# Attention and mixture-of-experts layer on eight cores: eight PSUM banks for the first pair's projections, projection parts ahead of a chunk's first AV, four row buffers and grouped roots in the tail

## What was changed

The first pair's projections go round all eight banks. In the iteration with a chunk's first AV, the projection parts stand ahead of the AV, those of the next two iterations with them, and the first AV waits for the first of the two copies only. `evict_x1T` comes first in ScalarE's loop. The first shared weights `wg` and `wu` are loaded after the last AV instead of after the last scaling; `K_p` moves to where they land, so that `avs` and `rcp` lie clear of them. In the tail, gathered rows have four pairs of buffers, the last quarter's weight loads are issued after the fourth, sixth and eighth row pairs instead of all after the second, and the layernorm's roots are taken for four or two rows at once, with no row finished in unit 30 and four in unit 31 (seven rows in both before).

```diff
 def parts_before(i):
+    if i % KT in (3, 4):
+        i += 5 - i % KT
     return min(len(PARTS), i * len(PARTS) // (QCN * KT - 10))
...
-    yg = al("yg", [128, 2, 2, D], F32)
+    yg01 = al("yg01", [128, 2, 2, D], F32)
...
+    nc.sbuf_base = spare[3]
+    yg2 = [al("yg20", [128, D], F32)]
+    nc.sbuf_base = slot_base[0] + 8192
+    yg2.append(al("yg21", [128, D], F32))
+    nc.sbuf_base = slot_base[7] + 8192
+    yg3 = [al("yg30", [128, D], F32), bob_s]
+    yg = [[yg01[:, 0, k, :] for k in range(2)], [yg01[:, 1, k, :] for k in range(2)],
+          [b[:] for b in yg2], [b[:] for b in yg3]]
     nc.sbuf_base = b0
+    K_p = al("K_p", [128, 2, N], BF16)
     avs = al("avs", [128, 2, QW], F32)
     rcp = al("rcp", [128, QW], F32)
-    K_p = al("K_p", [128, 2, N], BF16)
...
+    def proj_bank(n):
+        return pb[n % 8] if n < NG else pb[6 + n % 2]
...
-            bank = pb[6 + n % 2]
+            bank = proj_bank(n)
             if part == 0:
-                if n >= 2:
+                if n >= 8 and hp == 0:
+                    t.wait_ge(proj_copied, n - 7)
+                elif hp > 0:
                     t.wait_ge(proj_copied, n - 1)
...
+            if it % KT == 2:
+                next_projections()
             if it >= 2:
...
                 if ka == 0 and ia > 0:
-                    t.wait_ge(avs_set, 2 * (ia // KT))
+                    t.wait_ge(avs_set, 2 * (ia // KT) - 1)
                 t.matmul(pb[4][:], V_p[:, pa, ka, 0:128], es[:, ia % ESN, 0:512],
                          start=(ka == 0), stop=(ka == KT - 1))
+                if ka == 0 and ia > 0:
+                    t.wait_ge(avs_set, 2 * (ia // KT))
                 t.matmul(pb[5][:], V_p[:, pa, ka, 64:192], es[:, ia % ESN, 512:1024],
...
+            if it % KT != 2:
+                next_projections()
...
         def combine(i):
-            v.wait_ge(yg_in[i % 2], 32 * (i // 2 + 1))
+            v.wait_ge(yg_in[i % 4], 32 * (i // 4 + 1))
...
         for i in range(NT + 3):
+            if i >= 3:
+                evict_x1T(i - 3)
             if i < NT:
                 s.wait_ge(st_set, i + 1)
...
-            if i >= 3:
-                evict_x1T(i - 3)
...
+        def roots(a, b):
+            s.wait_ge(fst_set, b)
+            s.activation(out=lnv[:, a:b], in_=mv[:, a:b, 1], func=AF.Ln, bias=eps_s[:]).then_inc(fln_set, 1)
+            s.activation(out=nmean[:, a:b], in_=mv[:, a:b, 0], func=AF.Copy, scale=-1.0).then_inc(fln_set, 1)
+            s.wait_ge(fln_set, fln_count[b] - 1)
+            s.activation(out=rstd[:, a:b], in_=lnv[:, a:b], func=AF.Exp, scale=-0.5).then_inc(frs_set, 1)
+            s.wait_ge(fln_set, fln_count[b])
+            s.wait_ge(frs_set, fln_count[b] // 2)
+            for i in range(a, b):
+                s.activation(out=shift[:, i:i + 1], in_=nmean[:, i:i + 1], func=AF.Copy,
+                             scale=rstd[:, i:i + 1]).then_inc(shift_set, 1)
+
         def finish(i):
-            s.wait_ge(fst_set, i + 1)
...
+            s.wait_ge(shift_set, i + 1)
             if i >= 2:
                 s.wait_ge(store_out[i % 2], 16 * (i // 2))
...
-        for u in range(UA, SH_UNITS):
-            for fsub in range(4):
-                shared_silu_step(u * 4 + fsub)
-                if u >= SH_UNITS - 2 and fsub > 0:
-                    finish((u - SH_UNITS + 2) * 4 + fsub - 1)
-                if u == SH_UNITS - 1 and fsub == 0:
-                    finish(3)
-        for i in range(7, NT):
-            finish(i)
+        for i in range(SA, (SH_UNITS - 1) * 4):
+            shared_silu_step(i)
+        shared_silu_step((SH_UNITS - 1) * 4)
+        roots(0, 4)
+        shared_silu_step((SH_UNITS - 1) * 4 + 1)
+        finish(0)
+        shared_silu_step((SH_UNITS - 1) * 4 + 2)
+        finish(1)
+        finish(2)
+        shared_silu_step((SH_UNITS - 1) * 4 + 3)
+        finish(3)
+        for a, b in ((4, 8), (8, 12), (12, 14), (14, 16)):
+            roots(a, b)
+            for i in range(a, b):
+                finish(i)
...
-        g.wait_ge(attn_set, 2 * PAIRS * QCN)
+        g.wait_ge(av_done, ITER)
...
+            if fq == 0:
+                g.wait_ge(attn_set, 2 * PAIRS * QCN)
             g.dma_start(out=wd[par][:], in_=sdt[:, 4 * fq:4 * fq + 4, :]).then_inc(wd_in[par], 16)
...
         for i in range(NT):
-            if i >= 2:
-                g.wait_ge(f_set, 2 * (i - 1))
+            if i >= 4:
+                g.wait_ge(f_set, 2 * (i - 3))
...
-            if i == 1:
+            if i == 3:
                 g.dma_start(out=wg2[1][:], in_=sgt[:, :, (FA + 1) * 512:]).then_inc(wg2_in[1], 16)
+            if i == 5:
                 g.dma_start(out=wu2[1][:], in_=sut[:, :, (FA + 1) * 512:]).then_inc(wu2_in[1], 16)
+            if i == 7:
                 g.dma_start(out=wd2[1][:], in_=sdt[:, 4 * (FA + 1):, :]).then_inc(wd2_in[1], 16)
```

More of the change, by code:

```diff
@@ L253, in build_nc @@
     pin_step = sem("pin_step")
-    yg_in = [sem(f"yg_in{i}") for i in range(2)]
+    yg_in = [sem(f"yg_in{i}") for i in range(4)]
     x1td_out = sem("x1td_out")
@@ L259, in build_nc @@
         sem("f_set"), sem("fst_set"), sem("fbn_set"), sem("fln_set"), sem("frs_set"), sem("fo_set"))
+    shift_set = sem("shift_set")
     store_out = [sem(f"store_out{i}") for i in range(2)]
@@ L320, in tensor_program, with next_projections @@
                              start=True, stop=True).then_inc(s_done, 1)
+            def next_projections():
+                if it < ITER and hp + 1 < PAIRS:
+                    i = it % (QCN * KT)
+                    if i == 0:
+                        t.wait_ge(wqkv_in[(hp + 1) % 2], 16 * ((hp + 1) // 2 + 1))
+                    for j, part in PARTS[parts_before(i):parts_before(i + 1)]:
+                        project(hp + 1, j, part)
+            if it % KT == 2:
+                next_projections()
             if it >= 2:
@@ L820, in combine @@
         def combine(i):
-            v.wait_ge(yg_in[i % 2], 32 * (i // 2 + 1))
+            v.wait_ge(yg_in[i % 4], 32 * (i // 4 + 1))
             v.wait_ge(o_added, (UA - TCN + i // 4 + (TCN + 1 if i % 4 == 3 else 1)) * 8)
-            v.scalar_tensor_tensor(out=acc[:, i, :], in0=yg[:, i % 2, 0, :], scalar=vecs[:, 9, i:i + 1],
+            v.scalar_tensor_tensor(out=acc[:, i, :], in0=yg[i % 4][0], scalar=vecs[:, 9, i:i + 1],
                                    in1=acc[:, i, :], op0=ALU.mult, op1=ALU.add).then_inc(f_set, 1)
             v.wait_ge(f_set, 2 * i + 1)
-            v.scalar_tensor_tensor(out=acc[:, i, :], in0=yg[:, i % 2, 1, :], scalar=vecs[:, 10, i:i + 1],
+            v.scalar_tensor_tensor(out=acc[:, i, :], in0=yg[i % 4][1], scalar=vecs[:, 10, i:i + 1],
                                    in1=acc[:, i, :], op0=ALU.mult, op1=ALU.add).then_inc(f_set, 1)
@@ L932, in scalar_program @@
         evict_tile(TILES - 1)
-        def finish(i):
-            s.wait_ge(fst_set, i + 1)
[L935 to L942, removed]
+        def roots(a, b):
[9 more added lines that the diff above has]
+                             scale=rstd[:, i:i + 1]).then_inc(shift_set, 1)
+        def finish(i):
+            s.wait_ge(shift_set, i + 1)
             if i >= 2:
@@ L946, in finish @@
                          bias=shift[:, i:i + 1]).then_inc(fo_set, 1)
+        fln_count = {4: 2, 8: 4, 12: 6, 14: 8, 16: 10}
         s.wait_ge(ck_done, NCK)
-        for u in range(UA, SH_UNITS):
-            for fsub in range(4):
-                shared_silu_step(u * 4 + fsub)
-                if u >= SH_UNITS - 2 and fsub > 0:
-                    finish((u - SH_UNITS + 2) * 4 + fsub - 1)
-                if u == SH_UNITS - 1 and fsub == 0:
-                    finish(3)
-        for i in range(7, NT):
-            finish(i)
+        for i in range(SA, (SH_UNITS - 1) * 4):
[13 more added lines that the diff above has]
+                finish(i)
     def gpsimd_program(g):
@@ L1077, in gpsimd_program @@
         for i in range(NT):
-            if i >= 2:
-                g.wait_ge(f_set, 2 * (i - 1))
+            if i >= 4:
+                g.wait_ge(f_set, 2 * (i - 3))
             for k in range(2):
-                g.indirect_dma_start(out=yg[:, i % 2, k, :], out_offset=None, in_=ybuf,
-                                     in_offset=bass.IndirectOffsetOnAxis(slot_i[:, k, i:i + 1], 0)).then_inc(yg_in[i % 2], 16)
-            if i == 1:
+                g.indirect_dma_start(out=yg[i % 4][k], out_offset=None, in_=ybuf,
+                                     in_offset=bass.IndirectOffsetOnAxis(slot_i[:, k, i:i + 1], 0)).then_inc(yg_in[i % 4], 16)
+            if i == 3:
                 g.dma_start(out=wg2[1][:], in_=sgt[:, :, (FA + 1) * 512:]).then_inc(wg2_in[1], 16)
+            if i == 5:
                 g.dma_start(out=wu2[1][:], in_=sut[:, :, (FA + 1) * 512:]).then_inc(wu2_in[1], 16)
+            if i == 7:
                 g.dma_start(out=wd2[1][:], in_=sdt[:, 4 * (FA + 1):, :]).then_inc(wd2_in[1], 16)
```

## What the kernel has to compute

```python
# x: (4, 4096, 1024); 16 heads of 64; DFF 4096; 7 routed experts, top 2, and a shared one
def attn(x):
    qkv = (x @ Wqkv.T + bqkv).reshape(b, n, 16, -1).transpose(0, 2, 1, 3)
    q, k, v = split(qkv, 3, axis=-1)
    a = softmax(einsum('bhqd,bhkd->bhqk', q, k) / 8)
    return merge_heads(einsum('bhqk,bhkd->bhqd', a, v)) @ Wo.T + bo

def ffn(x):
    def swiglu(g, u, d): return silu(x @ g.T) * (x @ u.T) @ d.T
    out = swiglu(shared_gate, shared_up, shared_down)
    top_vals, top_idx = top_k(softmax(x @ router_w.T), 2)      # values scaled to sum 1
    for e in range(7):
        out += combine[:, e:e + 1] * swiglu(routed_gate[e], routed_up[e], routed_down[e])
    return out

x = layernorm(x + attn(x))
x = layernorm(x + ffn(x))
```

## The kernel as it stood

| | before |
|---|---|
| time, median of 3 runs | 4032.81 us (4023.87 to 4641.05) |
| the profiled execution: its own time, and its span | 4024.67 us, 4023.1 us |
| spans of the cores | 3997.9 to 4023.1 us |
| TensorE busy | 3817.7 us (95%) |
| ScalarE busy | 1499.6 us |
| VectorE busy | 1236.3 us |
| GpSimd busy | 568.9 us |

### One profiled run, no edit

The page is one execution under the profiler, slowest core; times in us unless marked ns, Lnnn a source line. Parts: engine busy times, 40 slices in busy tenths (PEclk is TensorE's granted clock), DMA queues, the critical chain, the costliest instruction groups (busy, mean ns, idle before and its releaser), DMA issues.

```text
span 4023.1 us, 65567 instructions; the slowest of 8 cores (3997.9 to 4023.1 us)
## 1 busy us (share of the span) xinstructions
PE 3817.7 (95%) x25026; PEld 2177.1 (54%) x25026; DVE 1236.3 (31%) x1829; ACT 1499.6 (37%) x1724; POOL 568.9 (14%) x634
## 2 busy tenths in 40 slices
PE   6999999999998896999999999999999999999987
PEld 3333333333322442444677777777777777777633
DVE  3444344344435632334211111111111111111165
ACT  2899889889898310111011111111111111111105
POOL 1000000000013003000112221112111121111130
PEclk9999999999999997999999999999999999999998
DMA  9999999997067875995789889798897987977762
GB/s 156 110 113 116 110 114 108 111 107 80 1 130 85 153 99 71 125 129 107 219 294 282 293 268 297 262 280 298 263 296 266 280 296 257 313 251 263 228 181 84
DMA packets 105867, 753.91 MB, mean 187 GB/s; under 512 B 19120, under 2 KB 39632, under 8 KB 59600
## 3 DMA queue, kind: packets, MB, share of 16 engines
q0 software_dynamic: 89744, 705.11, 77.8%
q1 hardware_dynamic: 15824, 44.62, 3.0%
HBM read 1069.78 MB, written 183.02 MB: 311 GB/s over the span
## 4 chain that ended last, share of the span: by engine, by line
PE 81%; DMA 6%; ACT 4%; DVE 3%; issue 3%; another core or an unknown queue 2%; POOL 1%; SPq 0%; DVEq 0%; ACTq 0%; POOLq 0%
PE pb L478 29%; PE pb L456 14%; PE pb L327 7%; PE ps L318 7%; PE pb L329 5%; PE pb L418 4%; PE pb L300 4%; PE pb L391 4%; PE pb L396 4%; ACT es L873 3%; PE pb L296 3%; DMA ring<-wbf,widx 2%; DMA wu<-sut 1%; DMA x1d<-x1b 1%
## 5 line engine op out<-in xcount | busy, mean ns | idle before, releaser
L478 PE MATMUL pb<-xgT,ring 128*128 128x256 bf16 x11264 | 1287.0, 273 | 6.3 <-DMA ring<-wbf,widx 2.9
L478 PEld LDWEIGHTS pb<-xgT,ring 128*128 128x128 bf16 x11264 | 1100.8, 98 | 205.1 <-issue 9.3
L873 ACT ACTIVATE es<-ps,nm_s 128x1024 bf16<-128x1024 f32 x1024 | 1095.3, 1123 | 112.0 <-PE ps L318 102.9
L928 ACT ACTIVATE s1r<-pb 128x512 bf16<-128x512 f32 x352 | 210.1, 597 | 1582.2 <-PE pb L478 1419.9
L813 DVE TENSOR_TENSOR hr<-s1r,pb 128x512 bf16<-128x512 bf16 x352 | 242.1, 688 | 1523.6 <-PE pb L478 1519.1
L456 PE MATMUL pb<-ring,hr 128*128 128x512 bf16 x2816 | 665.1, 379 | 0.0
L1061 POOL DMA_INDIRECT ring<-wbf,widx x286 | 269.7, 943 | 1259.5 <-PE pb L456 1140.9
L327 PE MATMUL pb<-es,V_p 128*128 128x512 bf16 x1024 | 399.1, 390 | 31.9 <-DVE avs L551 31.4
L318 PE MATMUL ps<-q_p,K_p 64*128 64x512 bf16 x2048 | 399.9, 386 | 20.6 <-ACT es L873 6.7
L456 PEld LDWEIGHTS pb<-ring,hr 128*128 128x128 bf16 x2816 | 275.5, 98 | 257.4
L329 PE MATMUL pb<-es,V_p 128*128 128x512 bf16 x1024 | 388.5, 379 | 0.0
(11 more groups left out here) (151 smaller groups left out, 1888.7 us busy)
## 6 DMA issues: line engine op xcount, KB each, us to landing
wbf<-wtab POOLq DMA_DIRECT2D x91, 1536.0 KB, 42.4
ybuf<-ystage SPq DMA_DIRECT2D x44, 512.0 KB
xT<-xt_in POOLq DMA_DIRECT2D x8, 1024.0 KB, 37.8
acc<-xq POOLq DMA_DIRECT2D x16, 512.0 KB, 12.2
wg<-sgt POOLq DMA_DIRECT2D x8, 1024.0 KB, 22.9
wu<-sut POOLq DMA_DIRECT2D x8, 1024.0 KB, 46.6
wd<-sdt POOLq DMA_DIRECT2D x8, 1024.0 KB, 48.0
out<-outb SPq DMA_DIRECT2D x16, 512.0 KB, 2.7
```

What stands on the lines that cost most here:

```text
L478: mm = t.matmul(pb[2 * part + s % 2][:, fb * 256:(fb + 1) * 256], ring[ring_slot(k)][:, w0:w0 + 128], xgT[:, tl % 2, kc, :], start=(kc == ...
L873: s.activation(out=es[:, it % ESN, :], in_=ps[it % 2][:], func=AF.Exp, scale=0.125, bias=nm_s[:, hp % 2:hp % 2 + 1]).then_inc(exp_done, 1)
```

## On the chip

Change in run time: -1.5%.

| | before | after |
|---|---|---|
| undisturbed runs | 4023.87 to 4035.86 us | 3958.07 to 4000.03 us, median 3962.13 |
| ratio of the two | | 0.9845, 95% interval 0.9804 to 0.9887 |
| the profiled execution: its own time, and its span | 4024.67, 4023.1 us | 3961.62, 3960.1 us |
| spans of the cores | 3997.9 to 4023.1 us | 3920.4 to 3960.1 us |

The change makes the kernel 1.55% faster. The medians over all ten runs each, 4153.84 and 3962.71 us, are not compared: six of the ten runs before (4122.8 us and more) and one after (4603.28 us, granted clock 0.81 to 0.82 on four cores and 0.99 on the others) were disturbed.

The account below looks back on a forecast made before the run. TensorE was taken to bound the kernel nearly everywhere the change acts. Terms 24 + 10 + 8 + 3 + 12 + 5 = 62 us, taken as 52 from 4032.8, gave 3980 us, range 3950 to 4008.

Parts of the forecast that it names:

- The wait on `avs` at a chunk's first AV: Attention, seven pairs with projections: parts ahead of the first AV and needing one copy cover 27 waits, saving 24 us.
- Wait on `wu`: Shared weights: starting wg and wu at the last AV saves one of three waits, 10 of 24.7 us.
- `evict_x1T` first: Transposes after attention: evicting x1T ahead of the statistics' root takes away 8 of the 13.9 us wait.
- Eight banks for the first pair: First pair's projections: x chunks arrive hardly faster than they are used, so eight banks give 3 us, not 10.
- Gathered rows in the tail: Tail: weight loads moved behind four row pairs no longer hold up gathers, the largest part of the adds' waits, 12 us.
- Grouped roots: Last stretch, TensorE busy 36.2 of 63 us: fewer silu and root switches on ScalarE give 5 us.
- Ten microseconds taken off the sum of 62: Whole kernel: some gains surface as later waits, ScalarE in attention having little slack, so 52 us is taken.
- The way to the other side: Attention and tail: ScalarE starved 0.7 us in 28 chunks, unit 28 stalled, finishes piled up at the end, giving 4050 us.

## Review

### Why the prediction was off in the size of the gain

The main cause of the measured 63 us (4024.67 to 3961.62 in the profiled executions, ratio 0.9845) is waits of TensorE taken away in two stages: 28.5 us in the tail of eight shared units (gathers of routed rows no longer stuck behind weight loads, and ScalarE's silus no longer held up by table loads), and 23.2 us at the attention chunks' first AV. Another 15 us are small differences in the other stages, some within their scatter. The forecast of 3980 us (3950 to 4008) was on the right side and its range holds the 3962 us measured. It expected 1.3% and 1.55% was measured; its time is 18 us too long. Two terms of the tail were mis-sized and a discount was taken that nothing called for. The sum of its six terms, 62 us, comes near the 66.9 us of the stage table partly by luck: two terms too small by 6.8 and 6.2 us stand against two too large by 4.5 and 2.3.

- **The wait on `avs` at a chunk's first AV, forecast 24 us.** Held: the stretch fell by 23.2 us, and with the parts in front and the finer wait as the only edits by 23.6. The parts of projection in front do most of it; with only the finer wait and no parts in front the stretch fell by 5.6 us. ScalarE did not take over: its idle time on S matmuls fell from 102.9 to 83.0 us, so there was slack for more.
- **Wait on `wu`, forecast 10 us.** Held in size, by luck in part: units 0 to 23 fell by 9.3 us, and by 6.6 in a kernel with only the eight banks, the earlier x1T eviction and the earlier loads; 6.1 of it are in units 3 and 4, where the next quarter's weights were late. None of the three waits in the 24.7 us stood ahead of the first shared unit, whose weights were now loaded earlier: 7.6 us stood ahead of unit 4, 12.9 ahead of unit 8 and 4.2 in the tail. Kernels with no edit there scattered by 3 us either way, and one with only the attention edits had half or more of these 6.1 us too, so the cause of this term is not fully settled. The long wait, ahead of unit 8, stayed: 37.6 us on the profiled core after.
- **`evict_x1T` first, forecast 8 us of a 13.9 us wait.** Too large: 3.5 us off the output projection and transposes (4.1 in the kernel with only the eight banks, this eviction and the earlier loads). The transposes then wait for the copy that feeds them, 12.9 us, where before they waited 13.9 us for the eviction and 2.6 for the copy. The term took the row for the eviction's own wait, but it names only the one of two things that came last.
- **Eight banks for the first pair, forecast 3 us.** 0.7 us. The reason given, that the x chunks arrive hardly faster than they are used (DMA share 1.04), was right and stronger than priced: 8.1 us of waits on the chunks behind the first stand where 0.8 us of them and 9.4 us of waits on evictions (3.1, 2.7, 2.7 and 0.9 us, a row each) had stood.
- **Gathered rows in the tail, forecast 12 us. This is the step that missed most.** Alone, four row buffers and the later loads took 18.8 us off the tail. The mechanism was named rightly, row gathers stuck behind three weight loads: with the loads put back in their old place in the changed kernel the tail is 15.0 us longer. The four buffers with the loads in their old place gained 2.3 us over two, which is within scatter. The size was taken from one DMA of the chain (15.25 us, cut to 12), a gather of the third row pair, which was issued behind the loads. It should have been read from the units: unit 25 took 42.4 us and 26 to 28 took 22.2 to 23.5, where an unhindered one takes 20.7, so 28 us were to be had in them. Nor was it the largest part of TensorE's 53.9 us of waits on VectorE's adds: 22.1 of them were one wait in shared unit 6, outside the tail, and the longest in the tail was 14.6. The Trainium skill, in "DMA: Bandwidth & Descriptors", section "Two DMAs through the same engine are not ordered", says that within one queue of one DMA engine descriptors start in order but are pipelined. The trace is in keeping with it: a gather issued right behind the loads landed after 28.24 us where one issued ahead of them (before) took 5.44.
- **Grouped roots, forecast 5 us.** As the only edit they took 11.2 us off the tail, 9.3 of it in its last two units. The forecast did not price the silu and root switches one by one and saw only the last 63 us. Its count of rows behind the last silu is one short: thirteen instead of ten, not twelve instead of nine. Ten of 13 table loads at 1.28 us go, and with them the pace of one silu per 5.68 us against TensorE's 3.45. The Trainium skill, in "ScalarE: Activation LUTs", section "What ACT_TABLE_LOAD costs", gives about 1283 ns for the load, which the trace confirms, and about 1380 ns more for a drain; here a silu starts 0.01 us behind its load and the load 0.02 us behind the row, so the switch costs 1.3 us and the measurement decides.
- **Ten microseconds taken off the sum of 62 for waits that come up elsewhere.** Not seen. Four kernels with one part each (attention; row buffers and later loads; grouped roots; all the rest) gave 23.6, 18.8, 11.2 and 11.5 us, 65.1 in all; the whole change took 66.3 us off the sum of the stage medians (4013.2 to 3946.9). The parts act in stages that follow one another, and no part is seen to give another's gain back. The agreement to 1.2 us is closer than the scatter of a single stage, some 3 us.
- **The way to the other side (ScalarE starved 0.7 us a chunk, unit 28 stalled by late loads, rows piled up at the end).** None happened: ScalarE waits less in sum (its longest single wait grew from 1.7 to 2.1 us), unit 28 takes 20.8 us instead of 23.5, and after the last down matmul 15.4 us remain instead of 15.6.

Two costs are left in the tail. Unit 31 takes 36.5 us where 27.6 would be unhindered: VectorE takes the statistics of five rows before the adds that free the banks for the last down matmuls. The timeline after shows the first and the last of the five, then the adds and the matmuls:

```profile
3931.07 0.21 DVE L861 BATCH_NORM_AGGREGATE mv<-bst 128x2 f32<-128x12 f32 x1
...
3937.58 0.21 DVE L861 BATCH_NORM_AGGREGATE mv<-bst 128x2 f32<-128x12 f32 x1
3937.82 2.48 DVE L781 TENSOR_TENSOR acc<-acc,pb 128x512 f32<-128x512 f32 x4
...
3938.66 6.29 PE L442 MATMUL pb<-wd,hbuf 128*128 128x512 bf16 x16 [6.36 <-DVE acc L781]
```

Unit 26 takes 27.9 us instead of 20.7 (35.4 on the profiled core), and 20.7 in the kernel with the loads in their old place. In the chain of waits after, the seventh row pair, issued right behind the second of the three loads, lands after 27.71 us and holds up the unit's down part, so the loads seem still to delay a gather, only a later one. No kernel with the loads placed later still was run.

```profile
3786.84 27.71 DMA yg<-ybuf,slot_i
3814.71 1.30 DVE acc L847
3818.73 6.51 PE pb L442 x16
```

### What to carry to other kernels

When a small, urgent transfer and large, patient ones are issued by one engine to one queue, order them by when their data is needed; more buffers do not replace that. Here four buffers with the loads early gained 2.3 us over two, within scatter, and moving the loads then gained 15.0; whether two buffers with later loads would have done is not known. A short wait that returns at every chunk can be hidden by independent work put in front of it, provided that the engine it feeds has idle time (the finer wait alone gave a quarter of the gain). Price a stage by its units against its unhindered unit, not by one link of the chain.

### What the runs showed that was not expected

- The largest wait that is left in the shared units of the profiled core is ahead of unit 8, and the change does not touch it. GpSimd issues the list scatters one after another (0.97 us each) before the next weight load, which then takes 36 us to land. The chain of waits after:

```profile
1503.57 3.57 DMA list_s<-slot_d
1507.24 0.51 issue
1507.77 0.50 POOL wg L1038
1508.27 0.42 issue
1508.69 36.41 DMA wu<-sut
1545.34 3.57 PE pb L415 x8
```

- On cores 4 to 7 there is a long wait in unit 6, which took 51 to 56 us there before and 47 to 52 after, against 20.7 on cores 0 to 3. On the profiled core before, TensorE waits 22.1 us of it for VectorE, and VectorE 21.8 us for something that the trace does not name; the cause is open.
- These waits spread the cores: units 0 to 23 took from 517 to 551 us on the eight cores after, and from 537 to 559 before. The kernel's time is that of the slowest core, which may be why parts that gained much in the median core's tail showed less in the best times: 18.8 us for the row buffers with the later loads showed as 4 to 8, and 11.2 for the grouped roots as 5.7 at most. This was not tried by itself.
